# Adaptive-norm transformer layer: transposes of the second batch and head-weight products of the first attention unit in another place of the order

## What was changed

On TensorE the transposes of batch 1 come between the two token tiles of batch 0, those of batch 2 behind the projection of batch 1; the products of unit 0 move from step 14 to step 13 of the loop, and those of unit 1 from behind the loop to step 14, ahead of the transposes of batch 13. The products of unit 0 wait for all the token tiles to be copied out of bank 0. On VectorE the rotation of unit 0 moves from step 15 to step 14, ahead of that step's rows, and that of unit 1 from behind the loop to the head of step 15. On GpSimd the wait for unit 0's rotation stands at the end of step 14 and no longer at the head of step 15, which leaves the order of its operations as it was. The two rotary buffers become one tile with the cosine and the rotated part of a unit side by side, and a tile of 37 floats that nothing uses shifts what is allocated behind it.

```diff
+        align = sb("align", [P, 37], F32, s_ctx)
         xhat = sb("xhat", [P, 2, NT * D], F32, s_ctx)
...
-        pe_cos = sb("pe_cos", [P, 2, S], F32, a_ctx)
-        pe_rot = sb("pe_rot", [P, 2, S], F32, a_ctx)
+        pe_both = sb("pe_both", [P, 2, 2, S], F32, a_ctx)
+        pe_cos, pe_rot = pe_both[:, :, 0, :], pe_both[:, :, 1, :]
...
             def queries(b, p):
                 if later(b, 1) or p >= 1:
                     pe.wait_ge(a_latq, NP * b + p)
+                else:
+                    pe.wait_ge(p_hsb, B)
...
             turn_x(0)
             project_x(0, 0)
+            turn_x(1)
             project_x(0, 1)
-            turn_x(1)
             for b in range(B - 1):
-                if b + 2 < B:
+                if 1 <= b < B - 2:
                     turn_x(b + 2)
                 project_x(b + 1, 0)
                 project_x(b + 1, 1)
+                if b == 0:
+                    turn_x(b + 2)
                 if b < 2:
                     modulation(b)
                 absorb(b)
-                if b == B - 2:
+                if b == B - 3:
                     pe.wait_ge(pe_lo_done, 4)
                     queries(0, 0)
+                if b == B - 2:
+                    queries(0, 1)
                 if b >= 1:
                     turn_q(b - 1)
                     turn_k(b - 1)
-            queries(0, 1)
...
             for b in range(B):
+                if b == B - 2:
+                    dve.wait_ge(ld_rope, 32)
                 if b == B - 1:
-                    dve.wait_ge(ld_rope, 32)
-                    rotate(0, 0)
+                    rotate(0, 1)
...
+                if b == B - 2:
+                    rotate(0, 0)
                 rows(b)
             keep_k(B - 2)
-            rotate(0, 1)
...
-                if b == B - 1:
+                finish_keys(b)
+                if b == B - 2:
                     finish_rope(0, 0)
-                finish_keys(b)
```

## The program it belongs to

```python
mod = (silu(c) @ wmod).reshape(16, 6, 1, 256)
sa, ca, ga, sb, cb, gb = (mod[:, i] for i in range(6))
h = layernorm(x) * (1 + ca) + sa
q = rmsnorm(h @ wq_a.T, q_norm_w) @ wq_b.T        # 192 wide -> 16 heads x (128 + 64)
kv = h @ wkv_a.T                                  # 64 latent + 64 rotary columns
q_pe, k_pe = apply_rope(q_pe), apply_rope(k_pe)   # x * cos + rotated halves * sin
kv_dec = rmsnorm(kv_c, kv_norm_w) @ wkv_b.T       # keys without position, and values
scores = (q . k) * 192 ** -0.5, causal;  attn = softmax(scores) @ v
x = x + ga * (attn @ wo.T)
# then a second layer norm, a gelu feed-forward with a router weight, and x + gb * ...
```

## Where the time went without the edit

| what | before |
|---|---|
| time, median of 3 runs | 882.59 us (882.51 to 882.74) |
| the profiled execution's own time | 883.48 us |
| its span in the profile | 881.7 us |
| TensorE matmul busy | 858.1 us (97%) |
| TensorE weight load busy | 782.6 us (89%) |
| VectorE / ScalarE / GpSimd busy | 630.6 / 621.0 / 690.7 us |
| chain that ended last | TensorE 88%, GpSimd 4%, VectorE 4% |

### Its profile

How to read it: one execution, slowest core, us unless ns; L and a number is a source line. 1 busy time by engine, 2 the same in 40 slices (tenths; PEclk the granted TensorE clock), 3 DMA queues, 4 the chain that set the end, 5 groups by cost and what they waited for, 6 DMA issues and landing times.

```text
span 881.7 us, 23982 instructions
## 1 busy us (share of the span) xinstructions
PE 858.1 (97%) x6856; PEld 782.6 (89%) x6856; DVE 630.6 (72%) x2704; ACT 621.0 (70%) x2109; POOL 690.7 (78%) x890
## 2 busy tenths in 40 slices
PE   6999999999999999999999999999998999999997
PEld 4677789999899998999989999899987999999997
DVE  6887667676676766767667676676767787777875
ACT  3687778777777777777777777777766655566553
POOL 2888888888988889888898888988887276767663
PEclk9999999999999999999999999999999999999999
DMA  9801000000000000000000000000003012211111
GB/s 316 253 2 45 1 3 8 0 6 0 6 6 0 6 0 6 6 0 6 0 6 6 0 6 0 6 6 0 6 1 115 13 60 59 59 55 46 49 46 42
DMA packets 20159, 27.63 MB, mean 31 GB/s; under 512 B 2240, under 2 KB 16320, under 8 KB 19616
## 3 DMA queue, kind: packets, MB, share of 16 engines
q1 hardware_dynamic: 19040, 26.81, 9.6%
q10 hardware_dynamic: 1056, 0.41, 0.2%
q0 software_dynamic: 32, 0.03, 0.1%
HBM read 22.99 MB, written 4.26 MB: 31 GB/s over the span
## 4 chain that ended last, share of the span: by engine, by line
PE 88%; POOL 4%; DVE 4%; issue 1%; ACT 1%; ACTq 0%; POOLq 0%; DVEq 0%
PE bank L589 18%; PE bank L617 10%; PE bank L448 10%; PE bank L449 10%; PE bank L450 10%; PE bank L600 9%; PE bank L568 3%; PE bank L574 3%; PE bank L569 3%; PE bank L575 3%; PE bank L570 3%; PE bank L486 2%; POOL probs L1559 1%; PE bank L670 1%; POOL rms_r L1500 1%
## 5 line engine op out<-in xcount | busy, mean ns | idle before, releaser
L1559 POOL TENSOR_TENSOR probs<-probs,row_inv 128x256 f32<-128x256 f32 (+1 forms) x256 | 210.1, 842 | 30.2 <-DVE row_inv L944 22.3
L1316 ACT ACTIVATE probs<-scored,row_min 128x128 f32<-128x128 f32 (+1 forms) x512 | 226.1, 445 | 1.2
L1326 ACT ACTIVATE pt<-bank 128x384 f32<-128x384 f32 x128 | 63.1, 493 | 117.9 <-PE bank L600 117.9
L916 DVE CUSTOM_DVE_ANT_0 scored<-bank,mask_pad 128x128 f32<-128x128 f32 x256 | 73.4, 287 | 99.4 <-issue 88.8
L1547 POOL TENSOR_TENSOR query<-pe_rot,pe_cos 64x256 f32<-64x256 f32 x128 | 92.9, 726 | 31.9 <-ACT query L1306 26.6
L589 PE MATMUL bank<-key_t,query 128*128 (+2 forms) x512 | 108.6, 335 | 1.7 <-POOL query L1549 1.6
L918 DVE CUSTOM_DVE_ANT_0 scored<-bank,mask_pad 128x256 f32<-128x256 f32 x256 | 107.4, 420 | 0.0
L600 PE MATMUL bank<-ident,probs 128*128 128x128 f32 x768 | 105.7, 274 | 1.5 <-DVE pt L937 1.0
L600 PEld LDWEIGHTS bank<-ident,probs 128*128 128x128 f32 x768 | 90.2, 141 | 17.8 <-POOL probs L1559 5.9
L589 PE MATMUL bank<-key_sw,query 128*128 (+2 forms) x512 | 104.7, 327 | 0.0
L1549 POOL TENSOR_TENSOR query<-pe_rot,pe_cos 64x256 f32<-64x256 f32 x128 | 94.1, 735 | 10.1
(11 more groups left out here) (168 smaller groups left out, 2692.3 us busy)
## 6 DMA issues: line engine op xcount, KB each, us to landing
mod_h<-mod_rows SPq DMA_DIRECT2D x16, 256.0 KB, 3.5
out_x<-f_out SPq DMA_DIRECT2D x15, 256.0 KB, 2.2
x_sb<-in_L_attn_hidden_states SPq DMA_DIRECT2D x3, 1024.0 KB, 15.5
mod_g<-mod_rows SPq DMA_DIRECT2D x16, 128.0 KB, 2.9
gate_a<-mod_rows SPq DMA_DIRECT2D x16, 128.0 KB, 2.9
qn_t<-in_L_ffn_w SPq DMA_DIRECT2D x2, 1024.0 KB, 7.6
wqn_nat<-in_wqn_rows SPq DMA_DIRECT2D x1, 1536.0 KB, 14.5
wmod_late<-in_L_wmod SPq DMA_DIRECT2D x1, 1024.0 KB, 12.5
```

What stands on the lines that cost most here:

```text
L1316: last = a(probs[:, p % 2, j, c], scored[:, p % 2, j, c], ACT.Exp, scale=-1.0, bias=row_min[:, p % 2, n:n + 1], accum_out=row_sum[:, p % 2 ...
L1559: last = g.tensor_tensor(part, part, inv[:, :, t:t + 1].broadcast_to([P, 2, n]), ALU.mult)
```

## Forecast, written ahead of the run

The prediction took TensorE, busy 97% of the span, to bound the kernel. Front 0 us and transition +1.2 to +1.9 us, entered as 1.6 on 882.6, gave 884.2 us, range 882.2 to 885.3.

## On the chip

The kernel needs nearly the same time, 0.17% more.

The changed kernel takes 884.12 us (median of 20 runs, 883.6 to 886.58), the kernel before beside it 883.19 us (20 runs, 882.39 to 883.81): ratio of the means 1.0017, 95% interval 1.001 to 1.0024 (all ratios of times here are of means; a group of long runs moves a mean more than a median). The runs of after form two groups: 14 lie between 883.6 and 884.5 us (median 884.0), 6 between 885.88 and 886.58 us (median 886.4). The 6 all show a mean granted TensorE clock of 0.998, the 14 show 1.000. The runs of before form one group. The profiled execution of after is one of the 6.

A forecast was written before the change was run, and what follows sets the result against it.

The forecast's parts named there:

- The front: First projections on TensorE: earlier transposes remove most of a 1.20 us wait on h_t, but the wait on mod_nat grows equally.
- Term: 0 us: Net effect claimed for the reordered transposes at the first projections: 0 us, saving and longer mod_nat wait cancelling.
- The end of the last projection: End of projection stage on TensorE: the first unit's 1.43 us of products go ahead, moving it from 80.89 to about 82.1.
- TensorE was to stand about 1.9 us: Behind the last projection: TensorE waits for ScalarE's squares and two latent copies about 1.9 us, where it stood 1.21.
- GpSimd's chain of 4.4 us: From the squares' end at 81.96, GpSimd's work takes 4.4 us to the first scores and starts 1.2 us later.
- A further 0.6 us at the second unit: VectorE rotating the second unit before the last batch's rows delays that batch's keys and that unit's scores by perhaps 0.6 us.
- The transition term: From projections to attention units: earlier products and later first scores cost +1.2 to +1.9 us, carried by TensorE to the end.
- The sum: Whole kernel: 882.6 + 1.6 = 884.2 us; chances faster 0.13, within 0.2% 0.47, slower 0.40.

The follow-up runs named there:

- the front alone: Kernel before with only batch 1's transposes between batch 0's token tiles and batch 2's behind batch 1's projection: median 883.17 us against 883.05, ratio 1.0007.
- the units alone: Changed kernel with the transposes put back in their old order, the earlier products of units 0 and 1 and rotary layout kept: median 883.62 us, ratio 1.0007.
- the layout alone: Kernel before with the rotary halves side by side and the 37 unused floats, its order unchanged: median 883.36 us, ratio 1.0001.

## Review

### Why the prediction came out as it did

The change made the kernel about 0.9 us slower in the median (884.12 against 883.19 us) and 1.5 us slower in the mean (ratio 1.0017). Two causes add up. The main one for the median is the earlier products of the first two attention units: they delay the last projection and, through ScalarE and GpSimd, the first scores, by 0.70 us in the profile with these products alone and as much in that of the changed kernel. The 14 executions that kept the clock took 884.0 us, 0.8 more than before; with the units' products alone earlier the kernel took 883.62 us, 0.57 above before, a difference that the times alone do not set apart from none. The second cause is that the new order of the transposes can leave TensorE idle in one piece ahead of the second modulation product, for 2.31 us in the profile. 6 of 20 executions show a lower mean clock and took 886.4 us; in the profiled one of the 6 the granted clock fell to half about 1 us into the product behind that wait. These 6 move the median by 0.1 us only, and the mean by 0.7.

The prediction said 884.2 us, with a time within 0.2% of before the likeliest (0.47) and a slower one next (0.40). The time is right, the account behind it only in part.

- The front, transposes of batch 1 moved ahead of half of the first projection, gains nothing: right, and for the reason given. In the profiled execution of the change a wait of 1.20 us on the modulated tokens (h_t) is gone, and 1.5 us come back as a longer wait on the copy of the first modulation product (mod_nat), since ScalarE still modulates batch 2 ahead of the squares of batch 1. With the front alone the executions at full clock took 883.0 us in the median against 883.05, and its two waits sum to 2.09 us where before had 2.05; 0.82 of the 2.09 stand at a projection for which the prediction had no wait. With ScalarE's squares put first in the changed kernel, the wait on mod_nat vanished and the kernel took 882.43 us.
- "Term: 0 us" for the front left out what a longer wait does to the clock. In executions without the fall the term is 0. In the profiled one with it, the product behind the wait and the transposes after it run at 1.2 GHz for the most part: from the product's start to the next projection of tokens it is 4.48 us (27.22 to 31.70) where it was 2.84 (26.51 to 29.35), 1.6 us more. Between the profiles of before and after, 0.71 us up to the product's start, these 1.64 and the 0.70 of the units make up the 3.05 us by which the first scores are late (89.55 against 86.50). The groups of runs lie 2.4 us apart; the other 0.8 us are not accounted for. One candidate is that in this profile TensorE also reached its full pace later in the first projections: the twelve matmuls from 15.10 took 4.81 us, the same twelve with the front alone, in an execution without the fall, 3.74. No run shows whether that goes with the fall in the others.
- Lengthening the same wait to 2.18 us in the kernel before, with its order kept, gave the fall in 3 of 11 executions; in the profiled one the wait's growth of 1.34 us and 1.68 us behind it make up the 3.0 us between the two spans. Shortening the wait to nothing in the changed kernel left no fall in 11.
- The end of the last projection was to move from 80.89 to about 82.1, 1.2 us: mis-sized. It moves 0.79 us, by the stretch from the projection of batch 14, though 1.43 us of products now precede it. In before that projection had itself waited 0.16 us for VectorE's rows, which the products now cover; the other 0.48 us are closer succession of the instructions ahead of it, for which no run shows the reason.
- TensorE was to stand about 1.9 us behind that projection for ScalarE's squares and two copies: it stood 1.36. The prediction took 80.89 for the projection's end and so put the squares' end 1.07 us behind it. By its row (78.90 and 2.39 us) the projection ends at 81.29, and 80.89 is the start of the products that overlap its end; the squares end 0.67 us behind it in before and 0.66 in after.
- GpSimd's chain of 4.4 us from the squares' end to the first scores: right, 4.5 us in both traces. It carries the 0.79 us on nearly whole, to 0.70.
- A further 0.6 us at the second unit, because VectorE rotates ahead of the last batch's rows: did not appear. With the units alone the second unit's scores come 0.54 us late, against 0.70 for the first. The transition term is thus 0.7 us and not 1.2 to 1.9.
- The sum started from 882.6 us, the median of three runs; 20 runs gave 883.2. That it came within 0.1 us of the measured time is luck: a transition put twice too large made up for a base 0.6 us too low and a clock fall left out.

The Trainium skill's page "TensorE: Matmul & The Clock Gate", section "What's actually happening", says that a clock gate gives the array two states, 1.2 and 2.4 GHz, by how busy the engine has lately been. The stretches behind the wait agree, with 0.50 for 28 to 30 us in the run with the lengthened wait. Its section "HAM oscillation — how this bites in real kernels" tells of matmuls that start cold behind a wait for a transfer. Here the wait was for a copy on VectorE, and the 3.55 us for a product of 1.88 us show the same.

### What to carry to other kernels

When work is moved on one engine, the fixed orders of the engines that feed it have to be moved with it: here calls changed about on ScalarE turn a front that gains nothing into one that gains about 1.2 us (882.43 us with it, 883.62 with the units' change alone). An idle piece of the bottleneck engine can cost more than its length: look at the granted clock behind each wait that a change makes longer, and at the spread of the runs and not the median alone. Products made earlier "to be ready" delay whatever stood behind them, and a consumer that hangs on that delayed work does not come sooner.

### What the runs showed of the hardware that was not expected

The same program loses its clock in some executions and not in others: 6 of 20 with the changed kernel, 3 of 12 with the front alone, 3 of 11 with the wait lengthened in the kernel before. In the two profiles with the fall TensorE had just waited 2.31 and 2.18 us in one piece; in the profile of the front alone, which is without it, 1.27 us and, some microseconds earlier, 0.82. Executions with the fall took 2.1 to 2.5 us more (medians 884.0 to 886.4, 883.0 to 885.46, 884.24 to 886.39). No such group was in 11 runs of the units alone, 10 of the layout alone, 11 with the squares first and 70 of the kernel before, whose profiles show 0.85 us or less of waiting on mod_nat. A smaller loss is there all the same: 12 of 35 runs of the kernel before show a mean granted clock of 0.999 and took 883.4 us in the median where the others took 882.9; no profile holds one of them.

TensorE also does not reach its full pace at the same moment in every execution, though the granted clock reads 1.00 in both profiles compared here. With TensorE's order unchanged, the first eight projection matmuls took 4.57 us in the profile of before and 3.82 in that of the layout alone. Counted from their start, the projection of batch 3 begins 0.75 us sooner there (16.49 against 17.24 us), which is as large as the effects that this document separates.
